# Moving two weight tiles, w_q, six output tiles and the chain of the keys in a decoder layer's prologue and loop

## The chip, the cores and the metric

The kernel runs on all 8 cores of one Trainium2 chip. The time is that of the slowest core, in microseconds (us) on the device. Each core computes 64 of the 512 tokens (2 batches of 256) from start to end; the cores exchange nothing. A run's profile is that of its slowest core, here core 5.

## The reference, cut to what matters

A decoder layer of three sublayers, each followed by a sum with its input and a layer norm:

```
x = layernorm(x + mamba(x))            # in_proj 512 -> gate 8192, x 8192, B 1024, C 1024, dt 128
                                       # conv of 4 taps and silu, scan over 128 heads, gate,
                                       # rms norm over 8 groups, out_proj 8192 -> 512
x = layernorm(x + attention(x, ctx))   # K = rms(rms(ctx) @ Wk.T + bk), Q = rms(x @ Wq.T + bq),
                                       # softmax(Q K.T / sqrt(512)) @ rms(ctx), 512 context rows
x = layernorm(x + ffn(x))              # 4-bit weights with scales and zero points by group:
                                       # silu(x @ w_gate) * (x @ w_up) @ w_down, 1376 wide
```

## The kernel before, in words

There are two programs, each with an instruction list for every engine: `prologue` (L136) and `main` (L670), the loop. The second starts on every engine only when all engines have ended the first, since the first one's buffers are given back between them.

**The prologue** computes what depends on all groups: dt, the 8 pairs of B and C tiles (`project`, L282), the keys of the attention, and tables for the 4-bit weights. Its engines walk over steps p (L360 on TensorE). At step p TensorE projects pair p and multiplies pair p - 3. ScalarE halves pair p + 2 (`halve`, L378: the rounded upper part of a weight tile; GpSimd makes the rest, `low`, L639), for which it waits on the pair's transfer. The keys' chain is laid out by `KEY_LAG`: ScalarE scales w_k at p = KEY_LAG - 1 (L432) and squares context rows at KEY_LAG and KEY_LAG + 1 (L412). TensorE projects keys c at p = KEY_LAG + c (L322), projects main tiles 0 and 1 and the first gate at KEY_LAG + 4 (L115 to L117, L124), and transposes the keys from KEY_LAG + 5 on (L334). VectorE adds the bias (L498) at KEY_LAG + 1 + c, scales the keys (L505) at KEY_LAG + 4 + c, and in between splits the scale tables (L582 to L590), takes the zero points apart (L595, L598) and expands group numbers (L553 to L575). GpSimd takes roots (L652) and the main tiles' low halves (L646).

SyncE issues nearly every transfer, in the order written. In the prologue it ends with main tiles 0 to 4, two tiles of decays (L240), then main tiles 5 and 6 (L246), which wait for GpSimd's low half of a tile (`lo_done`) and for the first gate product (`g_mm`), then w_q (L248), and then four stores of the tables to device memory (L251, L252, L254, L255), whose landing it waits for (L257).

**The loop** has 64 tiles of 128 channels, one a step, and 22 steps more. Step p projects tile p in three products of halves (L115 to L117) and, each second step, a pair of gates (L124). ScalarE halves tile p + 2 (L1093), takes the first tap and the silu, and at two of eight steps the exponentials of decays (L1119, L1121). VectorE does the taps (L131) and the weighting (L1214). The weight tiles (512 KB: x and gate) lie in a ring of 5 slots. SyncE (L800 on) walks over n: tile n is issued when its slot is free, that is when GpSimd has taken tile n - 5 (`w_lo`) and its gate product is done (`g_mm`). Output tiles o (256 KB, ring of 6) are issued at n = OUT_LOAD + o = 22 + o; the product that uses tile 0 stands at step 22. The packed gate and up weights (`q_gu`, four broadcast loads of 344 KB) are issued at the steps of `GU_LOADS` and wait for the loop's fourth expansion on VectorE (`hot`, L1327, step 10). The tables come back at n = 10 (L813), and are first used at step 13. w_q is used only behind the loop, but one semaphore counts it together with q_gu.

Of the kernel before, what the change touches and what calls it, by code (L numbers as in the profile page):

```python
# [22 lines left out]
HEADS, HEAD_DIM, GROUPS, TAPS = 128, 64, 8, 4  # L23
INTER = HEADS * HEAD_DIM
TILES = INTER // P
# [18 lines left out]
MASKED = -1.0e30  # L44
LN_EPS, GATE_EPS, RMS_EPS = 1e-5, 1e-5, 1e-6
OUT_LAG = 22
OUT_LOAD = 22
LOOP = 7
LOOP_STEP = 13
GU_STEPS = (66, 67, 69, 71, 73, 74, 75, 77, 78, 79, 80)  # L50
GROUP_STEPS = (2, 3, 6, 10)
GU_LOADS, TABLE_LOAD = (19, 22, 25, 28), 10
AHEAD = 2
EARLY_GATE = 1
TAPPED = 1
W_RING, O_RING, HALVES, CS_RING, X_BANKS, XS_RING = 5, 6, 3, 4, 3, 4
# [28 lines left out]
def reach(eng, sem, value):  # L85

    if value > 0:
        eng.wait_ge(sem, value)
# [17 lines left out]
def scale_rows(i):  # L106

    ch, kt, half = i // (2 * KT), i // 2 % KT, i % 2
    at, n = GU_COLS[ch % 2]
    return FF * (ch // 2) + FH * half + at, n, kt  # L110
# [25 lines left out]
def prologue(nc, dram, K, banks, sem):  # L136
# [35 lines left out]
    ld = {n: sem("p_ld_" + n) for n in "w_dt xt first wk scan ctx rows feat idx tab late".split()}  # L172
    pair_bank, bank_cb, bank_k, bank_kt = banks[0:3], (banks[3], banks[7]), (banks[4], banks[6]), (banks[5], banks[4])
    bank_dt, bank_tok = banks[2], banks[5]
    KEY_LAG = 5
    STEPS = KEY_LAG + KT + 6
    late = ("late", "x_tok", "shift_gu", "shift_dn", "group_dn")
    C_AT = COLS
# [2 lines left out]
    def on(p, lag, count):  # L181

        return p - lag if 0 <= p - lag < count else None

    with nc.Block() as block:  # L185
        @block.sync
        def _(sp):
            def load(dst, name, to):
                sp.dma_start(dst[:], dram[name]).then_inc(ld[to], 16)

            def load_pair(g):
                reach(sp, S["mm"], g - W_RING + 1)
                sp.dma_start(K["raw_w"][:, g % W_RING, :], dram["w_pair"][g]).then_inc(K["ld_w"][g % W_RING], 16)

            load(raw_dt, "w_dt", "w_dt")
            load(xt, "xt", "xt")
            load_pair(0)
            load(K["first"], "first", "first")
            load_pair(1)
            load(scan, "scan", "scan")  # L200
            for g in range(2, W_RING):
                load_pair(g)
            load(wk, "wk_t", "wk")
            load_pair(5)
            load(ctx_t, "ctx_t", "ctx")
            sp.wait_ge(S["dt_v"], 6)
            sp.dma_start(dram["cs_rows"], cs[:, COLS - OWN:]).then_inc(S["rows_out"], 16)
            sp.wait_ge(S["tab"], 3)
            sp.dma_start(sc[0:rows_gu, 0:cols_gu], dram["sc_gu"]).then_inc(ld["tab"], 16)
            sp.dma_start(sc[:, cols_gu:], dram["sc_dn"]).then_inc(ld["tab"], 16)  # L210
            sp.dma_start(qz[0:rows_gu, 0:cols_gu // PACK], dram["qz_gu"]).then_inc(ld["tab"], 16)
            sp.dma_start(qz[:, cols_gu // PACK:], dram["qz_dn"]).then_inc(ld["tab"], 16)
            load_pair(6)
            load(K["feat"], "ctx_tok", "feat")
            for n, name in enumerate(("bk", "kn_w", "qn_w")):
                sp.dma_start(rows[:, n, :], dram[name].partition_broadcast(P)).then_inc(ld["rows"], 16)
            load(idx_gu, "gi_gu", "idx")
            load(idx_kg, "gi_kg", "idx")
            load(number, "number", "idx")
            sp.dma_start(idx_t[:], dram["gi_gu_t"].partition_broadcast(TAB * GU_GROUPS)).then_inc(ld["idx"], 16)  # L220
            load(group_gu, "group_gu", "idx")
            load_pair(7)

            def load_main(n):
                sp.wait_ge(S["mm"], n + GROUPS - W_RING + 1)
                sp.dma_start(K["raw_w"][:, (n + GROUPS) % W_RING, :], dram["w_main"][n])\
                    .then_inc(K["ld_w"][(n + GROUPS) % W_RING], 16)

            load_main(0)
            load_main(1)  # L230
            for name in late:
                load(K[name], name, "late")
            load_main(2)
            sp.dma_start(K["idx_dn"], dram["gi_dn"].partition_broadcast(TAB * DN_GROUPS)).then_inc(K["ld_groups"], 16)
            load_main(3)
            load_main(4)
            sp.dma_start(K["fn_row"][:], dram["fn_w"].partition_broadcast(P)).then_inc(K["ld_fn"], 16)
            sp.wait_ge(S["rows_out"], 16)
            for q in range(2):
                sp.dma_start(K["csb"][:, q, :, :].rearrange("p h t -> p (h t)"),  # L240
                             dram["cs_rows"][QH * q:QH * q + QH].rearrange("h t -> (h t)").partition_broadcast(P))\
                    .then_inc(K["ld_cs"][q], 16)
            for n in range(W_RING, W_RING + AHEAD):
                sp.wait_ge(K["lo_done"], n - W_RING + 1)
                sp.wait_ge(K["g_mm"], 1)
                sp.dma_start(K["raw_w"][:, (n + GROUPS) % W_RING, :], dram["w_main"][n])\  # L246
                    .then_inc(K["ld_w"][(n + GROUPS) % W_RING], 16)
            sp.dma_start(K["wq"][:], dram["wq_t"]).then_inc(K["ld_late"], 16)  # L248
            flat = lambda name, a, c: dram[name].rearrange("(a g) n -> a (g n)", a=a).rearrange("a (p c) -> p a c", c=c)
            sp.wait_ge(S["tab"], 8)  # L250
            sp.dma_start(flat("t_gu", TAB, cols_gu), parts_sc[0:rows_gu, :, 0:cols_gu]).then_inc(K["t_out"], 16)  # L251
            sp.dma_start(flat("t_dn", TAB, cols_dn), parts_sc[:, :, cols_gu:]).then_inc(K["t_out"], 16)  # L252
            sp.wait_ge(S["zs"], PACK + 1)
            sp.dma_start(flat("z_gu", 1, cols_gu), zero[0:rows_gu, 0:cols_gu].unsqueeze(1)).then_inc(K["t_out"], 16)  # L254
            sp.dma_start(flat("z_dn", 1, cols_dn), zero[:, cols_gu:].unsqueeze(1)).then_inc(K["t_out"], 16)  # L255
            sp.wait_ge(ld["late"], 16 * len(late))
            sp.wait_ge(K["t_out"], 16 * 4)  # L257

        @block.tensor
        def _(pe):  # L260
# [99 lines left out]
            for p in range(STEPS):  # L360
# [4 lines left out]
                if on(p, 3, GROUPS) is not None:  # L365
                    products(p - 3)
                if on(p, KEY_LAG + 5, KT) is not None:
                    transpose_keys(p - KEY_LAG - 5)
                if on(p, KEY_LAG, KT) is not None:
                    project_keys(p - KEY_LAG)  # L370
                if on(p, KEY_LAG + 4, AHEAD) is not None:
                    project_main(p - KEY_LAG - 4)
# [297 lines left out]
def main(nc, dram, K, banks, sem):  # L670
# [27 lines left out]
    for i in range(4 * 2 * KT):  # L698
        n = scale_rows(i)[1]
# [26 lines left out]
    ld_w, raw_w = K["ld_w"], K["raw_w"]  # L726
# [4 lines left out]
    def slot(n):  # L731

        return (n + GROUPS) % W_RING

    def at(p, lag, every=1):

        n = p - lag
        return n // every if n >= 0 and n % every == 0 and n < TILES else None
# [40 lines left out]
    with nc.Block() as block:  # L779
        @block.sync  # L780
        def _(sp):
# [16 lines left out]
                             .broadcast_to([m // PACK, PACK, HID])).then_inc(ld_q[f >= LOOP], 16)  # L798

            for n in range(RAW_FIRST + OUT_LOAD):  # L800
                if W_RING + AHEAD <= n < TILES:
                    sp.wait_ge(S["w_lo"], n - W_RING + 1)
                    sp.wait_ge(S["g_mm"], (n - W_RING) // 2 + 1)
                    sp.dma_start(raw_w[:, slot(n), :], dram["w_main"][n]).then_inc(ld_w[slot(n)], 16)
                o = at(n, OUT_LOAD)
                if o is not None:
                    reach(sp, S["o_mm"], o - O_RING + 1)
                    sp.dma_start(raw_o[:, o % O_RING, :], dram["w_out"][o]).then_inc(ld_o[o % O_RING], 16)

                if n == TABLE_LOAD:  # L810
                    sp.wait_ge(K["t_out"], 16 * 4)
                    for to, name in ((K["tab_gu"], "t_gu"), (K["tab_dn"][:], "t_dn"), (K["zs_gu"][:], "z_gu"), (K["sz_dn"][:], "z_dn")):
                        sp.dma_start(to, dram[name]).then_inc(K["ld_tab"], 16)  # L813
                if n in GU_LOADS:
                    sp.wait_ge(S["hot"], len(GROUP_STEPS))
                    rows = HID // PACK // len(GU_LOADS)
                    row = rows * GU_LOADS.index(n)
                    sp.dma_start(K["q_gu"][2 * row:2 * (row + rows), :], dram["q_gu"][row:row + rows].unsqueeze(1)
                                 .broadcast_to([rows, 2, 2 * FF])).then_inc(K["ld_late"], 16)
                if n % QUAD == QUAD - 1 and 2 <= (n + 1) // QUAD < QUADS:  # L820
                    load_decays((n + 1) // QUAD)
                if (n - LOOP_STEP) % PER_GROUP == 1 and 0 <= (n - LOOP_STEP) // PER_GROUP < LOOP:
                    load_down((n - LOOP_STEP) // PER_GROUP)
                if n % PER_GROUP == 4 and 0 <= n // PER_GROUP < N_DN - LOOP:
                    load_down(LOOP + n // PER_GROUP)
# [793 lines left out]
```

## Time and profile before

| | us |
|---|---|
| median of 3 runs (376.4 to 379.13) | 376.94 |
| the profiled execution | 376.34 |
| its span on core 5, the slowest | 374.6 |
| spans of the cores 0 to 7 | 371.1, 370.2, 362.9, 367.9, 368.0, 374.6, 367.5, 370.9 |
| halving of pair 7 starts, cores 0 to 7 | 40.0, 38.5, 35.1, 39.4, 40.5, 42.5, 36.2, 39.4 |
| first ScalarE instruction of the loop, cores 0 to 7 | 73.0, 70.0, 69.7, 71.6, 72.1, 75.2, 69.2, 71.9 |
| TensorE busy | 333.4 (89%) |
| VectorE, ScalarE, GpSimd busy | 259.1, 200.8, 133.3 |

Busy shares are averages over stages. The prologue lasts from 0 to 75 us on core 5, the loop's 64 tiles to about 285, the attention and the feed-forward net to the end. What a change of one stage is worth is read there.

### The profile page before, as it was taken

What the parts mean: (1) busy time and instruction counts of PE and PEld (TensorE: products, weight loads), DVE (VectorE), ACT (ScalarE), POOL (GpSimd) and SP (SyncE); (2) the same over time, 40 slices, a digit from 0 to 9 for tenths busy, and PEclk for the clock granted to TensorE, in tenths of its full rate; (3) what the DMA queues carried; (4) which work ended last, traced back from release to release, by engine and by line L of the source; (5) the groups of instructions that cost most, each with busy time, mean ns of one, the idle gap of its engine ahead of it and who ended that gap; (6) DMA issues with size and microseconds to landing.
All of it is one profiled execution on the core that took longest, in us unless ns stands there. A gap on an engine that the chain in (4) does not pass through costs nothing.

```text
span 374.6 us, 8025 instructions; the slowest of 8 cores (362.9 to 374.6 us)
## 1 busy us (share of the span) xinstructions
PE 333.4 (89%) x2783; PEld 239.8 (64%) x2783; DVE 259.1 (69%) x610; ACT 200.8 (54%) x441; POOL 133.3 (36%) x128
## 2 busy tenths in 40 slices
PE   7995987196997998999999999999999988899983
PEld 3992745085885985787877877777775443555430
DVE  3572198267885978778878869879778698763422
ACT  3764435168686795488587596695794000122010
POOL 0521217055444734544635734735641010000000
PEclk9996999868998998999999999999999999899998
DMA  7999981576874999998998896896936900000000
GB/s 190 326 317 135 282 201 50 191 143 171 234 240 136 243 267 307 267 252 300 270 284 258 282 303 208 278 318 214 304 98 164 342 3 2 1 2 0 2 0 14
DMA packets 28074, 71.17 MB, mean 190 GB/s; under 512 B 5013, under 2 KB 5343, under 8 KB 27391
## 3 DMA queue, kind: packets, MB, share of 16 engines
q1 hardware_dynamic: 28035, 70.67, 65.3%
q8 instruction: 23, 0.38, 0.4%
q14 instruction: 16, 0.13, 0.1%
HBM read 70.33 MB, written 0.33 MB: 189 GB/s over the span
## 4 chain that ended last, share of the span: by engine, by line
PE 56%; issue 11%; ACT 6%; DVE 6%; DVEq 0%; POOLq 0%; POOL 0%; ACTq 0%
PE bank L115 10%; PE bank L124 7%; PE bank L117 7%; PE bank L116 7%; PE bank L908 7%; PE bank L885 6%; PE bank L870 2%; PE bank L979 2%; PE bank L871 2%; PE bank L863 1%; PE bank L933 1%; DVE under L1310 1%; ACT L1115 1%; PE bank L1006 1%; ACT v L1098 1%
## 5 line engine op out<-in xcount | busy, mean ns | idle before, releaser
L1445 POOL TENSOR_TENSOR w_lo<-raw_w,w_hi 128x512 fp32r<-128x512 f32 x61 | 79.4, 1302 | 106.5 <-ACT w_hi L1093 106.5
L131 DVE SCALAR_TENSOR_TENSOR v<-bank,first,v 128x256 f32<-128x256 f32 x192 | 91.9, 479 | 34.4 <-ACT v L1098 32.6
L115 PE MATMUL bank<-x_hi,w_hi 128*128 128x260 f32 x256 | 80.5, 314 | 2.4 <-ACT w_hi L386 1.7
L117 PE MATMUL bank<-x_hi,w_lo 128*128 128x260 f32 x256 | 74.0, 289 | 0.0
L116 PE MATMUL bank<-x_lo,w_hi 128*128 128x260 f32 x256 | 73.9, 288 | 0.0
L115 PEld LDWEIGHTS bank<-x_hi,w_hi 128*128 128x128 f32 x256 | 49.9, 195 | 23.5 <-issue 15.6
L1098 ACT ACTIVATE v<-bank,first 128x256 f32<-128x256 f32 x62 | 34.9, 562 | 48.2 <-PE bank L117 48.2
L116 PEld LDWEIGHTS bank<-x_lo,w_hi 128*128 128x128 f32 x256 | 49.9, 195 | 0.0
L117 PEld LDWEIGHTS bank<-x_hi,w_lo 128*128 128x128 f32 x256 | 49.8, 195 | 0.0
L124 PE MATMUL bank<-raw_w,late 128*64 128x128 f32 x512 | 36.2, 286 | 7.6 <-PEq L185 7.6
L1093 ACT ACTIVATE w_hi<-raw_w 128x512 fp32r<-128x512 f32 x61 | 37.8, 619 | 6.8 <-PEq L185 6.8
L124 PEld LDWEIGHTS bank<-raw_w,late 128*64 128x64 f32 x512 | 29.6, 144 | 8.2 <-issue 7.9
L908 PE MATMUL bank<-m_raw_o,m_yw 128*64 128x512 f32 x108 | 29.3, 597 | 0.0
L1115 ACT ACTIVATE m_xs<-v 128x256 f32<-128x256 f32 x64 | 26.3, 411 | 3.0 <-DVE v L131 2.9
L1214 DVE TENSOR_TENSOR m_x_dt<-bank,w_tok 128x256 f32<-128x256 f32 x64 | 26.5, 414 | 0.0
L870 PE MATMUL bank<-first,m_xs 128*128 128x128 f32 x64 | 18.1, 283 | 7.8 <-DVE m_x_dt L1214 7.4
L641 POOL TENSOR_TENSOR p_s_lo<-raw_w,p_s_hi 128x512 fp32r<-128x512 f32 x8 | 10.6, 1324 | 33.5 <-ACT p_s_hi L381 33.5
L885 PE MATMUL bank<-m_m_own,m_x_dt 128*64 128x64 f32 x256 | 22.2, 249 | 0.1
L1108 ACT ACTIVATE m_xd<-m_xs,late 128x64 f32<-128x64 f32 x64 | 21.7, 340 | 0.0
L322 PE MATMUL bank<-p_wk,p_ctx_t 128*128 128x512 f32 x32 | 16.7, 671 | 5.5 <-ACT p_wk L432 4.6
L885 PEld LDWEIGHTS bank<-m_m_own,m_x_dt 128*64 128x64 f32 x256 | 13.3, 137 | 11.4 <-issue 11.0
L1481 POOL TENSOR_TENSOR m_rln<-m_var,first 64x1 f32<-64x1 f32 x3 | 1.6, 541 | 51.9 <-DVE m_var L1371 51.9
(225 smaller groups left out, 625.4 us busy)
## 6 DMA issues: line engine op xcount, KB each, us to landing
raw_w<-in_w_main SPq DMA_DIRECT2D x64, 512.0 KB, 7.4
m_raw_o<-in_w_out SPq DMA_DIRECT2D x54, 256.0 KB, 6.8
raw_w<-in_w_pair SPq DMA_DIRECT2D x8, 512.0 KB, 9.7
csb<-cs_rows SPq DMA_DIRECT2D x16, 256.0 KB, 6.8
m_w_dn<-in_q_dn SPq DMA_DIRECT2D x10, 256.0 KB, 7.1
raw_w<-in_w_out SPq DMA_DIRECT2D x5, 512.0 KB, 7.8
q_gu<-in_q_gu SPq DMA_DIRECT2D x4, 344.0 KB, 11.8
p_wk<-in_wk_t SPq DMA_DIRECT2D x1, 1024.0 KB, 14.3
```

Of the source, the lines that this page charges most:

```text
L115: nc.tensor.matmul(out, w_hi, x_hi, start=first, stop=False)
L116: nc.tensor.matmul(out, w_hi, x_lo, start=False, stop=False)
L117: return nc.tensor.matmul(out, w_lo, x_hi, start=False, stop=last)
L124: ins = nc.tensor.matmul(out[n * OWN:n * OWN + OWN, :], x_own[:, kt, :], w[:, kt * P:kt * P + P], start=(kt == 0), stop=(kt == KT - 1), sk ...
L131: return nc.vector.scalar_tensor_tensor(out=v[:, 0:n], in0=pre[:, PAD - lag:PAD - lag + n], scalar=conv_w[:, col, TAPS - 1 - lag:TAPS - la ...
L885: ins = nc.tensor.matmul(bank_y[hs, o:o + OWN], x_dt[:, n % 3, s, hs], m[:, q % CS_RING, 2 * t + u, :], start=(s == 0), stop=(s == 1), ski ...
L908: nc.tensor.matmul(bank_acc[half:half + OWN, :], yw[:, g % 2, t, :], raw_out(n), start=(n < 2), stop=(n >= TILES - 2), skip_group_check=Tr ...
L1093: nc.scalar.activation(w_hi[:, n % HALVES, :], raw_w[:, slot(n), HID:], ACT.Copy).then_inc(S["w_hi"], 1)
L1098: nc.scalar.activation(v[:, n % 3, :], x_bank[n % X_BANKS][:, PAD:COLS], ACT.Identity, bias=K["conv_b"][:, n:n + 1], scale=K["conv_w"][:, ...
L1115: nc.scalar.activation(xs[:, n % XS_RING, :], v[:, n % 3, :], ACT.Silu).then_inc(S["silu"], 1)
L1214: nc.vector.tensor_tensor(x_dt[:, n % 3].rearrange("p s (u c) -> p s u c", u=2), bank_tr[:, 0:2 * P].rearrange("p (s u c) -> p s u c", s=2 ...
L1445: nc.gpsimd.tensor_tensor(w_lo[:, n % HALVES, :], raw_w[:, slot(n), HID:], w_hi[:, n % HALVES, :].bitcast(F32), ALU.subtract).then_inc(S[" ...
```

## The change

Four edits. `KEY_LAG` goes from 5 to 6: all steps of the keys' chain and of the tables that hang on it come one step later, and the prologue has 16 steps instead of 15. Main tiles 5 and 6 and w_q are issued by the loop's SyncE program (tile 5 at n = 5, tile 6 and w_q at n = 6), not by the prologue's. Output tiles 0 to 5 are issued at n = 9 to 14 instead of 22 to 27; the others stay. The four loads of `q_gu` go from n = 19, 22, 25, 28 to n = 16, 18, 20, 22.

```
-OUT_LOAD = 22
+OUT_FIRST, OUT_LOAD = 9, 22
-GU_LOADS, TABLE_LOAD = (19, 22, 25, 28), 10
+GU_LOADS, TABLE_LOAD = (16, 18, 20, 22), 10
-    KEY_LAG = 5
+    KEY_LAG = 6
...
-            for n in range(W_RING, W_RING + AHEAD):
-                sp.wait_ge(K["lo_done"], n - W_RING + 1)
-                sp.wait_ge(K["g_mm"], 1)
-                sp.dma_start(K["raw_w"][:, (n + GROUPS) % W_RING, :], dram["w_main"][n])\
-                    .then_inc(K["ld_w"][(n + GROUPS) % W_RING], 16)
-            sp.dma_start(K["wq"][:], dram["wq_t"]).then_inc(K["ld_late"], 16)
...
-                if W_RING + AHEAD <= n < TILES:
+                if W_RING <= n < TILES:
                     sp.wait_ge(S["w_lo"], n - W_RING + 1)
                     sp.wait_ge(S["g_mm"], (n - W_RING) // 2 + 1)
                     sp.dma_start(raw_w[:, slot(n), :], dram["w_main"][n]).then_inc(ld_w[slot(n)], 16)
-                o = at(n, OUT_LOAD)
+                if n == W_RING + 1:
+                    sp.dma_start(K["wq"][:], dram["wq_t"]).then_inc(K["ld_late"], 16)
+                o = at(n, OUT_FIRST) if n < OUT_FIRST + O_RING else at(n, OUT_LOAD) if n >= OUT_LOAD + O_RING else None
```

## Rows read from the trace of the kernel before

**Rows 1.** The page, core 5: TensorE's busy tenths in 40 slices.

```profile
PE   7995987196997998999999999999999988899983
```

**Rows 2.** Waits of SyncE's queue: line, awaited: us in total, times, longest.

```profile
SPq L245 <- PE bank L124: 12.4, 1, 12.4
...
SPq L257 <- DMA z_dn<-p_zero: 2.4, 1, 2.4
```

**Rows 3.** Order of time of SyncE, 60 to 80 us: start, duration, line, transfer.

```profile
61.50 0.81 SPq L246 DMA_DIRECT2D raw_w<-in_w_main  x2
62.35 0.42 SPq L248 DMA_DIRECT2D wq<-in_wq_t  x1
...
64.28 6.96 SPq L252 DMA_DIRECT2D t_dn<-p_parts_sc  x1
...
71.76 0.50 SPq L255 DMA_DIRECT2D z_dn<-p_zero  x1
75.08 0.62 SPq L797 DMA_DIRECT2D m_w_dn<-in_q_dn  x1
```

**Rows 4.** The tile wq: from its issue to its landing.

```profile
DMA to landing us min/median/max: 9.1/9.1/9.1
```

**Rows 5.** Order of time of ScalarE and TensorE around the hand-over.

```profile
67.09 1.26 ACT L470 ACTIVATE k_t<-bank 128x512 f32<-128x512 f32 x2 [0.87 <-PE bank L334]
...
75.27 1.98 PE L124 MATMUL bank<-raw_w,late 128*64 128x128 f32 x16 [7.55 <-PEq L185]
```

**Rows 6.** Order of time of ScalarE, 28 to 45 us.

```profile
30.30 2.57 ACT L432 ACTIVATE p_wk<-p_wk,first 128x512 f32<-128x512 f32 x4
42.53 0.63 ACT L381 ACTIVATE p_s_hi<-raw_w 128x512 fp32r<-128x512 f32 x1 [9.67 <-DMA raw_w<-in_w_pair]
...
44.17 0.62 ACT L412 ACTIVATE w_gu<-feat 128x512 f32<-128x512 f32 x1
```

**Rows 7.** Order of time of TensorE, 18 to 49 us: keys 0 and 1.

```profile
32.92 5.74 PE L322 MATMUL bank<-p_wk,p_ctx_t 128*128 128x512 f32 x8 [4.62 <-ACT p_wk L432]
...
41.23 3.65 PE L322 MATMUL bank<-p_wk,p_ctx_t 128*128 128x512 f32 x8
```

**Rows 8.** Order of time of VectorE, 54 to 76 us.

```profile
56.14 0.73 DVE L498 SCALAR_TENSOR_TENSOR w_gu<-bank,rr_f,p_rows 128x512 f32<-128x512 f32 x1
...
61.59 0.73 DVE L498 SCALAR_TENSOR_TENSOR w_gu<-bank,rr_f,p_rows 128x512 f32<-128x512 f32 x1
...
65.59 1.42 DVE L505 SCALAR_TENSOR_TENSOR w_gu<-w_gu,p_rr_k,p_rows 128x512 f32<-128x512 f32 x2 [1.43 <-POOL p_rr_k L652]
```

**Rows 9.** Core 2, ScalarE: halving of pair 7, first instruction of the loop.

```profile
35.13 0.63 ACT L381 ACTIVATE p_s_hi<-raw_w 128x512 fp32r<-128x512 f32 x1 [3.17 <-DMA raw_w<-in_w_pair]
...
69.72 0.63 ACT L1093 ACTIVATE w_hi<-raw_w 128x512 fp32r<-128x512 f32 x1 [7.58 <-PEq L185]
```

**Rows 10.** Windows (busy of PE, PEld, DVE, ACT, POOL; clock, DMA share, GB/s), then ScalarE.

```profile
76.00:78.00 2.00, 2.00 (x16) 1.67 (x13) 1.93 (x5) 0.99 (x3) 1.96 (x2) 0.50 0.29 85
...
80.18 0.57 ACT L1098 ACTIVATE v<-bank,first 128x256 f32<-128x256 f32 x1 [2.52 <-PE bank L117]
...
91.12 0.62 ACT L1093 ACTIVATE w_hi<-raw_w 128x512 fp32r<-128x512 f32 x1
```

**Rows 11.** Windows of core 5; then core 0, ScalarE's waits from 75 us on.

```profile
75.00:100.00 25.00, 21.68 (x177) 19.56 (x178) 18.45 (x35) 17.22 (x37) 12.50 (x10) 0.80 0.72 175
100.00:125.00 25.00, 22.68 (x237) 19.41 (x236) 19.54 (x42) 19.22 (x43) 11.25 (x10) 0.93 0.66 193
125.00:150.00 25.00, 23.18 (x215) 18.55 (x215) 20.77 (x47) 18.28 (x41) 13.70 (x13) 0.93 1.02 287
...
ACT w_hi L1093 <- DMA raw_w<-in_w_main: 14.5, 10, 2.9
```

**Rows 12.** Order of time around step 16: SyncE, then VectorE's fourth expansion.

```profile
104.80 14.24 SPq L804 DMA_DIRECT2D raw_w<-in_w_main  x4
...
105.81 0.91 DVE L1327 SCALAR_TENSOR_TENSOR hot_dn<-q_gu,group_dn,hot_dn 30x688 bf16<-30x688 bf16 x1
```

## The prediction

> **What bounds the kernel now.** I read the page's busy slices first [rows 1]. TensorE works in nine of ten slices, with one hole: slice 8 (65.6 to 75 us) has a tenth. That hole lies between the two programs, the prologue and the loop. The waits of SyncE say who holds it [rows 2]: L245 stood 12.4 us until the first gate product, L257 stood 2.4 us until z_dn had landed. SyncE's order of time shows why this is late [rows 3]: only at 61.50 could it issue tiles 5 and 6, then w_q, and behind them the four table stores. t_dn's issue took 6.96 us, ending at 71.24, just before w_q landed (62.35 + 9.1 = 71.45, [rows 4]). The last store was issued at 71.76, and the loop starts at 75.08. Meanwhile the other engines were done: ScalarE's last copy ended at 67.09 + 1.26 = 68.35, and TensorE waited 7.55 us [rows 5]. So the hand-over is bound by SyncE, by 75.08 - 68.35 = 6.73 us. After it the loop's own order and its engines bound the rest; the shift of its start passes to the end.
>
> **Part 1, the stores come out sooner.** Tiles 5, 6 and w_q (0.5 + 0.5 + 1.0 MB) leave the prologue. SyncE then waits for no gate product there: its stores wait for VectorE's splits and zero points alone. This takes the 6.73 us away if nothing else becomes late. What is late next is the prologue's own arithmetic, and the other edit makes that later.
>
> **Part 2, KEY_LAG 6.** It moves no work in or out, but on each queue it moves the chain behind another step. On ScalarE the four scalings of w_k stand at p = 4 today (30.30 to about 32.9). At p = 5 they stand behind the halving of pair 7, which waits for its transfer until 42.53 [rows 6]. After that come 1.64 us of work (to 44.17, where the squares start today), then the scalings, 2.62 us by today's distance from 30.30 to TensorE's start at 32.92 [rows 6, 7]. So the keys' first product starts at 44.17 + 2.62 = 46.8 instead of 32.92. TensorE may run pair 6 in between (it no longer stands behind the keys), but pair 7 stands behind the keys.
> From there in today's durations [rows 7]: keys 0, one pair and its products take 41.23 - 32.92 = 8.31, to 55.1. Keys 1 takes 3.65 and the products between about 0.25: to 59.0. Keys 2: to 62.65. The bias of keys 2, at 56.14 today, therefore starts at 62.65, 6.5 us later [rows 8]. Behind it VectorE does what it does today (5.45 us until the bias of keys 3 at 61.59), so the end of the arithmetic, 68.35 - 56.14 = 12.2 us behind that bias, comes at 74.85. Against this, today VectorE stands 1.43 us for GpSimd's root, queued there behind the third main tile's low half. With the chain later that half is out of the way: 73.4. The hand-over costs 0.4 us (75.08 less 71.76 + 0.50 + 2.4). The loop would start at 73.8 to 75.25; I take the middle, 74.5: 0.6 us sooner. Above that stand two bounds. Keys 0 took 5.74 us after a wait of 4.62, against 3.65 for keys 1; after a wait of some 14 us it could be 2 x 3.65 = 7.3, which is 1.6 more and gives 76.8. And t_dn's issue might cost 7 us of its own: today the stores took from the end of w_q's issue (62.77) to the loop's start 12.3 us; behind the splits, done a cast after the bias of keys 2 (63.4), the same gives 75.7. The last load of the prologue's ring, main tile 4, waits for pair 7's product and so is issued only at about 55, as are the two decay loads behind it; they have 19 us to 74.5 and cost nothing (without that cover, a landing like w_q's 9.1).
> The wait for pair 7 is what differs between cores: core 2 had it at 35.13 and started the loop at 69.7 [rows 9]. The same chain gives 74.5 - 7.4 = 67.1 there. Today late cores are partly forgiven; after the change each microsecond of pair 7 counts fully.
> TensorE's clock: after the wait of 7.55 us it is granted 0.50 (1.2 GHz) at 76 to 78 us [rows 10]. The Trainium skill, "TensorE: Matmul & The Clock Gate", in its part on the HAM clock gate, says that an idle engine falls to 1.2 GHz; by that rule keys 0 also runs slow after its 14 us wait, which speaks against KEY_LAG 6 and would put the sum at 1.6 us more. The trace agrees as far as rows 10 go.
>
> **Part 3, the start of the loop.** Without the 7.55 us wait the clock may stay at 2.4 GHz. ScalarE's first tap of tile 2 came at 80.18, 5.1 us behind the start; had TensorE's 4.9 of these (from 75.27) all been at 0.5, 2.45 us are won; nothing, if the last transposes' gaps put the clock down too. But w_q now stands ahead of tiles 7 and 8. From the loop's start there are queued: q_dn 0.25, tiles 5 and 6, w_q, tile 7, decays 0.25, tile 8: 3.5 MiB, 3.67 MB. At the 287 GB/s that a full queue moved [rows 11] that is 12.8 us, plus 2.4 for landing: 15.2 behind the start. By scaling today's 2.0 MiB in 71.45 - 61.50 = 9.95 us it is 17.4. Tile 8 is halved 16.0 us behind the start (91.12, [rows 10]). So between no stall and 1.4 us, and a faster start eats its own gain. I take -0.8, nearer the queue's rate, with -2.45 and +1.4 as ends.
> The Trainium skill, "DMA: Bandwidth & Descriptors", section Specifications, gives about 358 GB/s of HBM per core. As an estimate with it tile 8 would be in after 10.3 + 2.4 us and the whole 2.45 would be kept.
>
> **Part 4, the output tiles and q_gu.** Six loads of 256 KB move from steps 22 to 27 to steps 9 to 14, and q_gu's four of 344 KB (broadcast) from 19 to 28 to 16 to 22. The queue is full at 125 to 150 (share 1.02) and was at 0.72 and 0.66 in the 50 us before [rows 11]: the same bytes move from a full stretch to a half-free one. What it is worth: on core 5 nothing waits for these loads, so 0. On core 0 ScalarE stood 14.5 us in ten waits for tiles, the longest 2.9, yet that core was faster by 3.5 us, so it is no gain for the slowest. The new place of the first q_gu load makes SyncE wait at step 16 for VectorE's fourth expansion (ends 106.72) when it comes there at about 105.2 [rows 12]. That is 1.5 us, and behind it is queued only tile 17, which has no use before tile 16's; 0. The output loads 0 and 1 now go ahead of the tables' four small loads: 0.9 us each on a table first used steps later, 0.
>
> **Sum.** Core 5: -0.6 (start) - 0.8 (loop start) + 0 = -1.4. Its span of 374.6 becomes 373.2; the profiled execution took 376.34, 1.74 more than the span, so 374.9. That execution lies 0.60 under the median of the runs, 376.94; against the median 375.5.
>
> **Rivals.**
> *Faster:* pair 7's late landing is core 5's bad luck in this execution, and the cores that set the time are like core 2 or between. Start 67.1 against 69.7 is -2.6, and with the warm clock -2.45, that is -5.1: 371.9. For it: the seven other cores had the pair 2 to 7.4 us sooner. Against: the time is the slowest of eight, and someone is late in each run. Chance 0.22.
> *Slower:* w_q and the output tiles starve the tile ring. In 75 to 100 us core 5 moved 175 GB/s, 4.4 MB of the 7.2 that 287 GB/s allow. The change adds w_q and two tiles, 2.1 MB, and 1.6 MB of output tiles: 8.1. The 0.9 MB too many are 3.2 us of lateness, with tile 8's 1.4 it is 4.6: 381.5 by the median. It decides if the queue moves under 324 GB/s there and the ring's slack is under 3.2 us. For it: the share was 0.72 there, so tiles had a nearly free queue. Against: core 5 had no wait for a tile even at share 1.02. Chance 0.18.
> *It does not do what it says:* t_dn's issue is slow by itself, the hand-over stays with SyncE: start 75.7, clock low again, 377.6. Chance 0.15. The end of t_dn's issue beside w_q's landing speaks against.
> The forecast itself: 0.45.
>
> **The numbers.** 375.5 us. The forecast's own range: start 73.8 to 76.8, loop -2.45 to +1.4: 373.2 to 380.0. For 8 in 10 the range reaches to the faster rival and leaves out most of the slower: 371.5 to 380.5. A change of this kernel under 1% (3.8 us) can't be told from none by a measurement like this. Faster by more than that (under 373.2): the faster rival and nothing of the forecast, 0.22. Slower (over 380.7): 0.18. Within: 0.60.
>
> **What would show it.** In the new profile: ScalarE's w_k scalings directly behind the wait for pair 7, some 13 us of idle TensorE ahead of the first keys product, the last product of the prologue 5 to 6 us later than today, and t_dn's issue under 1.5 us. TensorE's hole at the hand-over under 2 us. TensorE's clock in the loop's first 4 us at 1.00. Tile 8's halving about 14 to 17 us behind the start. ScalarE waits for tiles fewer in 125 to 200 us on core 0, and some in the loop's first 30. The prediction is wrong if the loop starts before 71 on the slowest core, or if ScalarE waits over 3 us for tiles ahead of step 15.

## The result and the profile after

The changed kernel takes 381.41 us in the median of 4 runs (380.17 to 385.02), against 377.02 for the kernel before on the same chip: ratio 1.0124, interval 1.0063 to 1.0184. It is slower by about 4.4 us. The forecast was 375.5 with a range up to 380.5, so it missed on the high side; the slower rival had said 381.5. The profiled execution took 380.81. Its spans on cores 0 to 7 are 374.3, 378.9, 377.3, 379.0, 377.5, 370.6, 374.6 and 374.8: core 3 is the slowest, and the rows of after are from it unless said otherwise. A kernel's executions fall into a faster and a slower state; ratios here are of the faster ones alone, medians are of all, and the profiled executions of experiments 6 and 9 were slower ones.

The page comes first: TensorE's busy tenths, what the DMA engines moved, the chain that ended last, and the group of ScalarE's halvings (busy, mean ns, idle before and what ended it). Lines from 245 on stand 4 to 6 lower than in the rows of before.

```profile
PE   6979099868778879999999999999999988799983
...
DMA  7999927088999998899999888998954920000000
...
PE 45%; DMA 12%; issue 12%; DVE 7%; ACT 2%; POOL 1%; SPq 0%; DVEq 0%; POOLq 0%; ACTq 0%
...
L1089 ACT ACTIVATE w_hi<-raw_w 128x512 fp32r<-128x512 f32 x61 | 37.9, 621 | 21.0 <-DMA raw_w<-in_w_main 20.6
```

Against [rows 1] the hole of slice 8 is gone (now an 8), and another stands in slice 5 (37.9 to 47.4 us). Slices 9 to 15 have 6 to 8, where five of these seven were nines. The chain now has 12% of DMA, and ScalarE waits 20.6 us for tiles; core 5 had no such wait before, core 0 had 14.5 [rows 11].

**The prologue.** ScalarE, then TensorE, in order of time (start, duration, line, operation, idle before and what ended it):

```profile
42.32 0.63 ACT L375 ACTIVATE p_s_hi<-raw_w 128x512 fp32r<-128x512 f32 x1 [9.51 <-DMA raw_w<-in_w_pair]
...
43.96 2.55 ACT L426 ACTIVATE p_wk<-p_wk,first 128x512 f32<-128x512 f32 x4
...
46.56 6.34 PE L316 MATMUL bank<-p_wk,p_ctx_t 128*128 128x512 f32 x8 [8.93 <-ACT p_wk L426]
...
55.46 3.65 PE L316 MATMUL bank<-p_wk,p_ctx_t 128*128 128x512 f32 x8
...
74.18 0.60 ACT L464 ACTIVATE k_t<-bank 128x512 f32<-128x512 f32 x1 [0.33 <-PE bank L328]
75.11 0.63 ACT L1089 ACTIVATE w_hi<-raw_w 128x512 fp32r<-128x512 f32 x1 [0.33 <-PEq L185]
```

The scalings stand 1.64 us behind the halving of pair 7, the keys begin 4.24 us behind it, and the loop starts at 75.11, 32.8 behind it. It follows 0.33 us behind ScalarE's last copy, where [rows 5] and [rows 3] had 6.73.

**SyncE**, 66 to 87 us, in order of time:

```profile
66.42 0.27 SPq L245 DMA_DIRECT2D t_gu<-p_parts_sc  x1
66.73 0.93 SPq L246 DMA_DIRECT2D t_dn<-p_parts_sc  x1
...
68.20 0.70 SPq L249 DMA_DIRECT2D z_dn<-p_zero  x1
75.05 0.62 SPq L791 DMA_DIRECT2D m_w_dn<-in_q_dn  x1
75.78 0.99 SPq L798 DMA_DIRECT2D raw_w<-in_w_main  x2
76.82 0.73 SPq L800 DMA_DIRECT2D wq<-in_wq_t  x1
77.64 1.63 SPq L798 DMA_DIRECT2D raw_w<-in_w_main  x1
...
85.17 1.85 SPq L804 DMA_DIRECT2D m_raw_o<-in_w_out  x1
```

t_dn's issue takes 0.93 us instead of 6.96 [rows 3], and the last store is out at 68.90, more than 5 us ahead of the end of the arithmetic. SyncE no longer holds the hand-over.

**The loop's start.** TensorE's first transposes, then ScalarE's halvings of tiles 5, 7, 8 and 12:

```profile
75.23 1.09 PE L124 MATMUL bank<-raw_w,late 128*64 128x128 f32 x16 [1.09 <-PEq L185]
...
82.68 0.63 ACT L1089 ACTIVATE w_hi<-raw_w 128x512 fp32r<-128x512 f32 x1 [0.89 <-DMA raw_w<-in_w_main]
...
90.21 0.63 ACT L1089 ACTIVATE w_hi<-raw_w 128x512 fp32r<-128x512 f32 x1 [2.10 <-DMA raw_w<-in_w_main]
...
94.88 0.63 ACT L1089 ACTIVATE w_hi<-raw_w 128x512 fp32r<-128x512 f32 x1 [3.04 <-DMA raw_w<-in_w_main]
...
107.75 0.63 ACT L1089 ACTIVATE w_hi<-raw_w 128x512 fp32r<-128x512 f32 x1 [3.49 <-DMA raw_w<-in_w_main]
```

Sixteen transposes take 1.09 us where they took 1.98 [rows 5]: TensorE starts the loop warm, that is at its full clock. But tile 8 is halved 19.8 us behind the start, not 16.0. The windows say why (busy of PE, PEld, DVE, ACT, POOL, then clock, DMA share, GB/s):

```profile
75.11:77.11 2.00, 1.88 (x23) 1.74 (x24) 1.97 (x4) 1.73 (x4) 1.29 (x1) 1.00 0.00 0
77.11:94.88 17.77, 13.31 (x114) 12.04 (x113) 11.80 (x21) 10.78 (x21) 7.82 (x7) 0.90 0.91 243
75.11:94.88 19.77, 15.19 (x134) 13.78 (x135) 13.76 (x24) 12.51 (x25) 9.11 (x7) 0.91 0.82 218
75.00:79.00 4.00, 3.77 (x39) 3.63 (x40) 3.85 (x7) 2.71 (x7) 3.13 (x3) 1.00 0.34 47
75.00:100.00 25.00, 18.12 (x170) 16.20 (x171) 17.25 (x31) 16.92 (x37) 11.77 (x10) 0.93 0.85 238
100.00:125.00 25.00, 20.55 (x213) 17.52 (x212) 17.67 (x41) 16.79 (x38) 10.57 (x9) 1.00 1.00 254
125.00:150.00 25.00, 20.59 (x220) 17.46 (x221) 19.59 (x44) 18.34 (x41) 13.02 (x13) 1.00 0.99 244
```

The queue's share is 0.85 in the first 25 us and then 0.99 to 1.00 for 50, where [rows 11] had 0.72, 0.66 and 1.02. TensorE is busy for 59.3 of these 75 us against 67.5 in [rows 11]. The clock is as good as before or better, so it is not the cause. The chain in order of time, its three longest pieces of DMA:

```profile
79.95 14.91 DMA raw_w<-in_w_main
...
106.64 16.19 DMA raw_w<-in_w_main
...
127.73 13.47 DMA raw_w<-in_w_main
```

Tiles decide the end for 44.6 us of the stretch up to 141 us. Each of the three takes longer than the page's median from issue to landing (9.2 us, 7.4 before).

**All eight cores** say it more fairly than the slowest. I took from each core's order of time the halving of pair 7, the first instruction of the loop (the start), and SyncE's first issue of a pair of output tiles into the weight tiles' ring, which waits for the low half of tile 59 (called the loop's end here). Means over the eight cores of the profiled execution, in us:

| kernel | start behind pair 7 | loop |
|---|---|---|
| before | 32.6 | 207.3 |
| after | 32.6 | 213.1 |

Pair 7 itself came 1.2 us later on the mean (40.2 against 39.0). The change need not have done that: every edit made here lies behind its load, and over the thirteen profiled kernels its mean runs from 37.3 to 41.1. The part behind the loop is 89 to 93 us in both. So the start moved by nothing relative to its transfer, and the loop lost 5.8 us. The mean span went up by 6.8 us (369.1 to 375.9), the slowest by 4.4: the slowest core of before was the one with the latest pair 7, and its span stood 5.5 us above the mean; that of after stands 3.1 above. Each mean is from one execution, and its eight loops spread (204.2 to 209.3 before, 209.8 to 215.8 after). By that spread a mean of the loop is uncertain by some 0.6 to 0.7 us (an estimate), so a difference near 1 us between two kernels is not told from none.

### The profile page after: what moved, and what is told of

The parts are those of the page before. It is cut to its first block, busy times and chain, and to the rows that moved or that the text cites. A ratio compares the mean times of both kernels' runs of the same rounds, so it can differ in the third digit from the quotient of the medians.

```text
span 379.0 us, 8025 instructions; the slowest of 8 cores (370.6 to 379.0 us)
## 1 busy us (share of the span) xinstructions
PE 332.3 (88%) x2783; PEld 238.6 (63%) x2783; DVE 263.7 (70%) x610; ACT 200.2 (53%) x441; POOL 132.7 (35%) x128
## 4 chain that ended last, share of the span: by engine, by line
PE 45%; DMA 12%; issue 12%; DVE 7%; ACT 2%; POOL 1%; SPq 0%; DVEq 0%; POOLq 0%; ACTq 0%
DMA raw_w<-in_w_main 12%; PE bank L115 7%; PE bank L904 7%; PE bank L124 6%; PE bank L117 5%; PE bank L116 5%; PE bank L881 5%; PE bank L866 2%; PE bank L867 1%; DVE under L1306 1%; PE bank L859 1%; PE bank L1002 1%; POOL w_lo L1441 1%; PE bank L929 1%; DVE raw_w L1306 1%
## 5 line engine op out<-in xcount | busy, mean ns | idle before, releaser
L1441 POOL TENSOR_TENSOR w_lo<-raw_w,w_hi 128x512 fp32r<-128x512 f32 x61 | 80.8, 1325 | 104.1 <-ACT w_hi L1089 104.1
L131 DVE SCALAR_TENSOR_TENSOR v<-bank,first,v 128x256 f32<-128x256 f32 x192 | 92.0, 479 | 34.6 <-ACT v L1094 32.9
L115 PE MATMUL bank<-x_hi,w_hi 128*128 128x260 f32 x256 | 79.1, 309 | 0.0
L117 PE MATMUL bank<-x_hi,w_lo 128*128 128x260 f32 x256 | 72.5, 283 | 0.0
L116 PE MATMUL bank<-x_lo,w_hi 128*128 128x260 f32 x256 | 72.5, 283 | 0.0
L115 PEld LDWEIGHTS bank<-x_hi,w_hi 128*128 128x128 f32 x256 | 48.5, 189 | 20.2 <-issue 14.2
L1094 ACT ACTIVATE v<-bank,first 128x256 f32<-128x256 f32 x62 | 34.6, 558 | 36.5 <-PE bank L117 36.5
L1089 ACT ACTIVATE w_hi<-raw_w 128x512 fp32r<-128x512 f32 x61 | 37.9, 621 | 21.0 <-DMA raw_w<-in_w_main 20.6
L116 PEld LDWEIGHTS bank<-x_lo,w_hi 128*128 128x128 f32 x256 | 48.5, 190 | 0.0
L117 PEld LDWEIGHTS bank<-x_hi,w_lo 128*128 128x128 f32 x256 | 48.4, 189 | 0.0
L124 PE MATMUL bank<-raw_w,late 128*64 128x128 f32 x512 | 34.9, 279 | 8.8 <-issue 6.5
L124 PEld LDWEIGHTS bank<-raw_w,late 128*64 128x64 f32 x512 | 28.5, 140 | 9.8 <-issue 9.7
L131 DVE SCALAR_TENSOR_TENSOR p_v<-bank,first,p_v 128x256 f32<-128x256 f32 (+1 forms) x48 | 14.9, 374 | 12.4 <-ACT p_v L388 12.4
## 6 DMA issues: line engine op xcount, KB each, us to landing
raw_w<-in_w_pair SPq DMA_DIRECT2D x8, 512.0 KB, 10.7
p_wk<-in_wk_t SPq DMA_DIRECT2D x1, 1024.0 KB, 15.6
```

The costliest lines, as they stand in the source:

```text
L115: nc.tensor.matmul(out, w_hi, x_hi, start=first, stop=False)
L116: nc.tensor.matmul(out, w_hi, x_lo, start=False, stop=False)
L117: return nc.tensor.matmul(out, w_lo, x_hi, start=False, stop=last)
L124: ins = nc.tensor.matmul(out[n * OWN:n * OWN + OWN, :], x_own[:, kt, :], w[:, kt * P:kt * P + P], start=(kt == 0), stop=(kt == KT - 1), sk ...
L131: return nc.vector.scalar_tensor_tensor(out=v[:, 0:n], in0=pre[:, PAD - lag:PAD - lag + n], scalar=conv_w[:, col, TAPS - 1 - lag:TAPS - la ...
L1089: nc.scalar.activation(w_hi[:, n % HALVES, :], raw_w[:, slot(n), HID:], ACT.Copy).then_inc(S["w_hi"], 1)
```

## The experiments

Theory A: two separate effects cancel in the prologue (the stores come free, the keys' chain takes it back), and in the loop w_q and the output tiles, now in the first 50 us, make tiles late. The rivals were, by experiment, that the order of the stores is not what bound the hand-over, that the later chain is hidden, that the output tiles cost nothing, or that q_gu's earlier load is to blame. Edits are against the kernel before unless said otherwise; ratios are to the kernel before, on the same chip at the same time.

**1. The move alone.** Tiles 5, 6 and w_q into the loop, all else as before.

```
-            for n in range(W_RING, W_RING + AHEAD): ...   # and the load of wq
-                if W_RING + AHEAD <= n < TILES:
+                if W_RING <= n < TILES:
+                if n == W_RING + 1:
+                    sp.dma_start(K["wq"][:], dram["wq_t"]).then_inc(K["ld_late"], 16)
```

> Of the change only tiles 5 and 6 and w_q issued by the loop; KEY_LAG 5, output tiles and q_gu as before. Theory A (the loop is longer because the transfer queue is overfull in its first 50 us, the keys' lag costs only the start): the loop starts at the end of the arithmetic, 62 to 69 us by core, 5 to 7 us sooner than before; the loop's length grows by 1 to 3 us by w_q ahead of tiles 7 and 8; time 371 to 374. Rival B (taking w_q and the two tiles into the loop costs what the earlier start gives, whatever else is in the queue): loop 6 us longer, time 376 to 378.

Measured: 373.96 against 377.49, ratio 0.9877 (0.9815 to 0.994). The start comes 26.7 us behind pair 7 instead of 32.6, the loop takes 209.7. Theory A. The move is a gain; it is worth 5.9 us at the hand-over and loses 2.4 in the loop.

**2. The six output tiles alone.**

```
-                o = at(n, OUT_LOAD)
+                o = at(n, OUT_FIRST) if n < OUT_FIRST + O_RING else at(n, OUT_LOAD) if n >= OUT_LOAD + O_RING else None
```

> Of the change only the six output tiles at steps 9 to 14. Theory A: 1.6 MB more in the loop's first 30 us on a queue that is 0.72 busy there, none of it ahead of tiles 5 to 8: ScalarE's waits for tiles in 85 to 125 us grow, those in 125 to 160 shrink; net 0 to +2, time 377 to 379. Rival B (the output tiles are what starves the ring): +4 to +5, 381 to 382. Rival C (they bring a gain on their own, as the full stretch at 125 to 150 us is relieved): -2, 375.

Measured: 377.43 against 377.49, ratio 0.997 (0.9921 to 1.0019). Start 32.2, loop 208.6. Alone they cost nothing that can be told, as the forecast had it.

**3. The changed kernel with its output tiles back** at steps 22 to 27 (the edit of 2 undone).

> The changed kernel with the output tiles back at steps 22 to 27. Theory A: the loop starts as in the changed kernel (70 to 75 us), its length is 1 to 3 us shorter: 378.5 to 380.5. Rival B (output tiles starve the ring): loop as before the change, 376 to 377. Rival C (output tiles early are a relief): 382 or more.

Measured: 377.25 against 377.49, ratio 1.0019 (0.9978 to 1.0061). Start 32.2, loop 209.1. This is below what theory A expected and just above B's 376 to 377, though the loop is not back at B's "as before the change" (207.3). In the changed kernel the output tiles cost 4.0 us of the loop and 1% of the time (1.0124 against 1.0019), where alone they cost 1.3 and no time. I had expected costs that add. A reason would be that alone these loads take what the queue has free, and that the changed kernel leaves nothing free; that is argued. How much dearer they are is less sure than 4.0 against 1.3 looks: three other pairs of kernels below (each with q_gu moved too) have 2.3 (8 against 4), 2.7 (5 against 1) and 3.4 (6 against 11, KEY_LAG too). In the last pair w_q is not in the first steps at all, so it is not w_q's megabyte alone that makes them dear.

**4. The stores first.** As before, but tiles 5, 6 and w_q are issued behind the four table stores, still in the prologue.

```
             ...   # the four stores of the tables
+            for n in range(W_RING, W_RING + AHEAD): ...
+            sp.dma_start(K["wq"][:], dram["wq_t"]).then_inc(K["ld_late"], 16)
```

> The kernel before with one edit: in the prologue SyncE issues the four table stores ahead of tiles 5, 6 and w_q. Theory A: the stores land by about 64 us, the hand-over is bound by the arithmetic (62 to 69 us by core), tiles 5 and 6 and w_q fly over the hand-over; loop start 5 to 7 us sooner, the loop's length as before plus 0 to 1: time 370 to 373. Rival B (the hand-over's gain is given back in the loop whoever issues the tiles, since the tile ring and the queue set the pace): time 376 to 377.

Measured: 370.89 against 377.49, ratio 0.9818 (0.9738 to 0.9898). Start 26.8, loop 207.3. SyncE of its slowest core, core 3, in order of time:

```profile
52.88 0.26 SPq L245 DMA_DIRECT2D t_gu<-p_parts_sc  x1
53.19 4.35 SPq L246 DMA_DIRECT2D t_dn<-p_parts_sc  x1
...
58.67 0.82 SPq L253 DMA_DIRECT2D raw_w<-in_w_main  x2
59.54 0.42 SPq L255 DMA_DIRECT2D wq<-in_wq_t  x1
64.57 0.60 SPq L797 DMA_DIRECT2D m_w_dn<-in_q_dn  x1
```

Only the order of seven issues is changed, and 1.8% comes of it: the loads go out 5 us ahead of the loop, and the loop is as long as before. Experiment 7 shows that w_q still takes back 1.9 us that the loop could have won.

**5. The changed kernel with KEY_LAG 5.**

```
-    KEY_LAG = 6
+    KEY_LAG = 5
```

> The changed kernel with KEY_LAG 5 again (tiles, w_q, output tiles and q_gu as changed). Theory A (two additive costs: the keys' lag makes the start 6 to 7 us later, the loads in the loop's first 50 us make the loop 4 to 6 us longer): start 64 to 68 us as with the move alone, loop 211 to 215: time 375 to 378. Rival B (the lag costs nothing, since the start is bound by SyncE or by pair 7 either way): 380 to 382.

Measured: 374.4 against 375.28, ratio 0.9951 (0.991 to 0.9992). Start 26.4, loop 212.4. Theory A by start and loop, with the time 0.6 below its range: the later chain costs 6.2 us at the start, and the loop keeps its loss.

**6. The changed kernel with w_q late.**

```
-                if n == W_RING + 1:
+                if n == 52:
                     sp.dma_start(K["wq"][:], dram["wq_t"]).then_inc(K["ld_late"], 16)
```

> The changed kernel with w_q issued at step 52 of the loop instead of step 6. Theory A: 1.0 MB less ahead of tiles 7 and 8 and of the output tiles; the start stays at 70 to 75 us, the loop is 2 to 4 us shorter, time 377 to 379. Rival B (tiles 5 and 6, issued only at the loop's start, are what is late; w_q is behind them and harmless): 380 to 382, ScalarE's first wait for a tile unchanged.

Measured: 378.08 against 375.28, ratio 0.9974 (0.9915 to 1.0034). Start 32.3, loop 209.7. w_q is first used at 326 us in the kernel after; taken out of the first steps it gives the loop 3.4 us back, as theory A had it.

**7. Stores first, and w_q late:** experiment 4 with w_q at n = 52.

> The kernel before with the table stores ahead of tiles 5 and 6 in the prologue and w_q at step 52 of the loop. Theory A: start 64 to 66 us as with the stores first, the loop without w_q in its first 5 us 0 to 2 us shorter: time 369 to 371. Rival B (w_q's 1.0 MB hurts more in the full stretch than over the hand-over): 371 to 373.

Measured: 367.03 against 375.28, ratio 0.978 (0.9738 to 0.9822). Start 26.8, loop 205.4, 1.9 shorter than before; the time is 2.0 us below theory A's range. Its ratio is the lowest of all, clearly faster than both kernels, but its interval overlaps with those of experiments 4 and 11. TensorE and the windows of its slowest core, core 2:

```profile
64.39 1.09 PE L124 MATMUL bank<-raw_w,late 128*64 128x128 f32 x16 [1.20 <-PEq L185]
...
65.00:90.00 25.00, 21.32 (x224) 18.96 (x220) 21.70 (x43) 18.89 (x42) 14.90 (x12) 1.00 0.68 186
90.00:115.00 25.00, 22.33 (x221) 19.15 (x222) 19.57 (x42) 19.00 (x43) 12.55 (x11) 0.93 0.73 213
```

The share of the queue is 0.68 and 0.73 in the 50 us behind the start, and TensorE starts warm (1.09 us for the transposes, clock 1.00).

**8. Stores first, with the output tiles and q_gu early:** experiment 4 with both other edits of the change.

> The stores ahead of tiles 5, 6 and w_q in the prologue, and with them the change's output tiles at steps 9 to 14 and q_gu at 16 to 22. Theory A (the output tiles cost only where tiles 5, 6 and w_q are in the loop's queue as well): as with the stores first alone, 370 to 372. Rival B (they cost 4 us wherever the loop starts early): 374 to 376.

Measured: 369.73 against 375.28, ratio 0.9862 (0.9804 to 0.992). Start 27.0, loop 209.6, 2.3 more than in 4. The time is 0.3 below theory A's range. With the better order of the stores most of the gain stays. The early loads take some of it back by the loop alone; in time, 0.9862 and 0.9818 can't be told apart.

**9. KEY_LAG 6 alone.**

```
-    KEY_LAG = 5
+    KEY_LAG = 6
```

> Of the change only KEY_LAG 6; tiles 5 and 6 and w_q still ahead of the stores in the prologue. Theory A (the lag makes the whole chain behind pair 7 later by 6 to 7 us, and here SyncE's wait for the first gate product is part of it, so nothing hides it): the gate product ends about 7 us later, stores and start too: start 27 + 13 = 39 to 41 us behind pair 7, that is 76 to 82, time 382 to 385. Rival B (the lag is free, as the prologue is bound by the transfers): 375 to 378.

Measured: 386.82 against 379.17, ratio 1.0157 (1.0094 to 1.022). Start 39.9, loop 209.6. SyncE, then TensorE, of its slowest core, core 5:

```profile
69.92 0.81 SPq L246 DMA_DIRECT2D raw_w<-in_w_main  x2
70.78 0.42 SPq L248 DMA_DIRECT2D wq<-in_wq_t  x1
...
72.81 6.68 SPq L252 DMA_DIRECT2D t_dn<-p_parts_sc  x1
...
83.52 1.98 PE L124 MATMUL bank<-raw_w,late 128*64 128x128 f32 x16 [9.34 <-PEq L185]
```

With the stores where they were, the first gate product and all behind it come 8.4 us later than in [rows 3], and nothing is forgiven: 7.3 us at the start on the mean, as theory A had it. The median is above its range, the ratio means some 6 us.

**10. q_gu alone** at steps 16 to 22.

```
-GU_LOADS, TABLE_LOAD = (19, 22, 25, 28), 10
+GU_LOADS, TABLE_LOAD = (16, 18, 20, 22), 10
```

> Of the change only q_gu at steps 16 to 22. Theory A: the four loads move from the full stretch into a half-free one, nothing waits for them: 0 to -1, time 374.5 to 377.5 (as the kernel before on the same chip). Rival B (SyncE's wait at step 16 for VectorE's fourth expansion holds tile 17 and costs): +1 to +3, with ScalarE's wait for tile 17 seen behind step 15.

Measured: 377.0 against 379.17, ratio 0.9942 (0.9895 to 0.9989). Start 32.3, loop 208.3. It costs no time; that it gains is not shown by the loop, which is 1.0 longer. SyncE's wait at step 16 costs nothing that the time shows.

**11. The move alone, with w_q late:** experiment 1 with w_q at n = 52.

> KEY_LAG 5, tiles 5 and 6 issued by the loop, w_q at step 52; output tiles and q_gu as before the change. Theory A (with the move alone the loop was 2.4 us longer on the mean of the cores, by w_q ahead of tiles 7 and 8): the loop is back at 206 to 208 on the mean, start 64 to 68: 368 to 371. Rival B (tiles 5 and 6 issued only at the loop's start are what lengthens it): loop 209 to 210 as with the move alone, 371 to 373, with TensorE idle ahead of the gate product of tiles 4 and 5.

Measured: 371.46 against 379.17, ratio 0.9803 (0.976 to 0.9846). Start 26.9, loop 206.3, 3.4 shorter than in 1: w_q is the part of the move that the loop paid for. The time alone would also fit the rival, 371 to 373; the loop, where it said 209 to 210, decides against it.

**Where in the loop it is lost.** From each core's order of time, how long behind the start tiles 6, 8, 16, 32 and 63 are halved (means of eight cores, us):

| kernel | 6 | 8 | 16 | 32 | 63 |
|---|---|---|---|---|---|
| before | 11.9 | 15.6 | 40.7 | 96.6 | 200.4 |
| after | 10.7 | 18.8 | 47.2 | 101.7 | 206.3 |
| 3, output tiles back | 10.1 | 18.3 | 42.2 | 98.6 | 202.3 |
| 6, w_q late | 10.5 | 15.6 | 43.2 | 98.5 | 202.9 |
| 1, move alone | 10.9 | 18.8 | 42.8 | 99.1 | 202.9 |
| 11, move, w_q late | 11.1 | 15.7 | 39.7 | 96.0 | 199.5 |
| 2, output tiles alone | 12.0 | 15.7 | 43.3 | 97.4 | 201.8 |
| 7, stores first, w_q late | 10.1 | 13.8 | 38.7 | 95.0 | 198.6 |

Between tiles 6 and 8 the kernels with w_q there take 7.9 to 8.2 us, those without 3.7 to 5.1: w_q costs about 3.2 at tile 8, and it stays (after less 6 is 3.2 there and 3.4 at the end; 1 less 11 is 3.1 and 3.4). Between 8 and 16 the output tiles cost: 28.4 us in after against 23.9 in experiment 3. Alone they cost 2.6 at tile 16 too, but 1.8 of that is given back by tile 32; that the queue has less to do later is a likely reason, not tried by itself. In after 1.9 of 5.0 is given back by tile 32, and 4.0 remain at the end. Tile 6 comes 1.2 us sooner in after, and 1.8 in experiment 7, where the gain stays to the end. I put this down to the warm start: in the nine kernels with a short hand-over tile 6 comes 10.1 to 11.1 us behind the start, in the four others (before, 2, 9 and 10) 11.9 to 12.1. No run changes the clock alone.

## Why the prediction was wrong

**Part 1 (the stores come free): right.** t_dn's issue took 0.93 us (said: under 1.5), SyncE was done 5 us ahead of the arithmetic, TensorE's hole at the hand-over was 1.09 (said: under 2), and experiments 1 and 4 show 5.9 and 5.8 us of the 6.73 on the mean of the cores. The third rival, that t_dn's issue is slow by itself, falls.

**Part 2 (KEY_LAG 6): right in mechanism, and the start in its bounds.** The scalings came directly behind pair 7, the keys 4.24 us behind it as worked out. Keys 0 took 6.34 us, 0.6 above the old 5.74 and not the 1.6 of the bound. The start was said to be 32.0 us behind pair 7, with 31.3 to 34.3 as bounds; it was 32.8 on core 3 and 32.6 on the mean. TensorE was idle for 8.93 us ahead of the keys, since pair 6 ran in between; the text allowed for that, but its list of signs said 13, which missed. Experiments 5 and 9 show the price, 6.2 and 7.3 us. Parts 1 and 2 nearly cancel, as the sum had it (-0.6). Also right is that each microsecond of pair 7 now counts fully: over the cores the start stood 31.5 to 34.6 us behind pair 7 before, and 32.1 to 33.1 after. The bound of 1.6 for a slow keys 0 was too high because keys 0 ran at half clock before too. Windows around keys 0, first before, then after:

```profile
33.00:35.00 2.00, 2.00 (x3) 0.97 (x4) 0.00 (x0) 0.00 (x0) 0.00 (x0) 0.50 1.09 56
35.00:37.00 2.00, 2.00 (x3) 0.80 (x3) 0.00 (x0) 0.00 (x0) 0.00 (x0) 0.50 0.82 68
...
46.56:50.00 3.44, 3.44 (x4) 1.50 (x5) 1.15 (x5) 2.38 (x7) 1.11 (x2) 0.50 0.88 238
```

In after the granted clock is 0.50 behind the idle 8.93 us, and keys 0 took 6.34 us where keys 1 took 3.65. The Trainium skill, "TensorE: Matmul & The Clock Gate", Part 1: The HAM clock gate, says that an idle engine falls to 1.2 GHz; the trace agrees.

**Part 3 (the loop's start): the step that failed.** The sum took -0.8 with +1.4 as the bad end. The warm clock was right (1.00 in the first 4 us), though it won 1.2 us by tile 6 and not up to 2.45. The landing of tile 8 was wrong: 19.8 us behind the start on core 3, where I worked out 15.2 and 17.4. On the mean tile 8 is 3.2 us later than before, and 4.4 later than the warm start alone would put it. The term that was mis-sized is the queue's, in bytes and in rate, and the windows above give both. From the start to tile 8's halving it moved 218 GB/s over 19.77 us, 4.3 MB; on the eight cores it was 4.2 to 4.8. My list ended at tile 8 with 3.67 MB, and in the first 2 us nothing moved, so nothing older was in flight: some 0.65 MB issued behind tile 8 moved ahead of its halving, at my rate 2.3 us. And from 77.11 us on the queue moved 243 GB/s, not the 287 of one full stretch of before: 2.7 us for these 4.3 MB. Those first 2.0 us are 0.4 less than my 2.4 for landing. Together that is the missing 4.6. Experiment 6 has the same excess without w_q: 3.4 MB moved on the mean of the cores where 2.6 are on the list. Nor did I price tile 5 (halved 7.6 us behind the start on core 3, with 0.89 us of waiting). The same part weighed a rule: the Trainium skill, "DMA: Bandwidth & Descriptors", Specifications, gives about 358 GB/s of HBM per core. The measurement decides: in the windows of 25 us the full queue moved no more than 287, and the estimate by 358, 12.7 us for tile 8, was the furthest from the 19.8 that it took.

**Part 4 (output tiles): the other step that failed.** The argument, "the same bytes move from a full stretch to a half-free one", priced at 0, holds alone (experiment 2: 1.3 us of loop, no time). It was made against the old shares of 0.72 and 0.66, though Part 3 of the same change had just filled that stretch with w_q and two tiles. In the changed kernel they cost 4.0 us of the loop (experiment 3). The step should have been costed on the queue as the change leaves it. Which of the other edits makes them dear is not isolated: with w_q late the price is still 3.4 (6 against 11). q_gu's and SyncE's waits at 0 were right (experiment 10).

**The rivals.** The slower one, that w_q and the output tiles starve the ring, is what happened. Its price was 1.4 for tile 8 and 3.2 for the bytes too many. It measured 3.4 for w_q and 4.0 for the output tiles, less 1.2 to 1.8 won by the clock; 5.6 to 6.2 against the loop's 5.8. Of its point of decision the rate was met (238 to 254 GB/s, under 324); the slack was not measured by itself, but tiles came late. I gave it 0.18 because core 5 had no wait for a tile at share 1.02. That was read from one core: core 0 of the same execution stood 14.5 us for tiles, core 7 14.1 and core 3 7.1, the other five 0.6 or nothing. After the change all eight stood 14.5 to 21.4. The evidence that slack was short stood in [rows 11], and I had used it only to say that it was no gain for the slowest core. The faster rival fails by the loop alone; its premise, that the slowest core was one with a late pair 7, was right, and the mean of the cores rose by more than the slowest.

## What to carry to other kernels

When two edits put loads into one stretch of a queue, cost the second on the share that the first leaves, not on the old profile: here the same six loads cost no time alone and about 1% in the changed kernel. When you work out when a load lands, count also what is issued behind it: part of that moves first. Stores that someone waits for go ahead of loads that nobody needs yet; swapping the order in place gave 1.8%. Moving a load that is first used some 250 us later out of the crowded stretch shortened the loop by 1.9 to 3.4 us in three pairs of kernels (4 and 7, after and 6, 1 and 11). Read slack for late transfers from all the cores: the slowest may owe its place to something else, and so hide that the others are already waiting.

## What the runs showed of the hardware

A small store's issue on SyncE (t_dn) took 5.75 to 7.69 us on all 32 cores of the four kernels in which w_q and two tiles stand directly ahead of it (before and experiments 2, 9, 10), 0.88 to 0.96 on the eight of after, and 0.86 to 4.96 in experiments 1, 4, 5, 7, 8 and 11, where it is issued at 50 to 58 us, sooner behind the prologue's last tiles. So the issue is slow where large loads were issued just ahead of it; which limit it meets is left open. Second, a full queue does not move one rate: at a share of 1.00 to 1.02 it moved 254 GB/s in after and 287 before, in windows with other mixes of loads. What in the mix sets it was not tried. Third, a tile's load does not have the engines to itself until it has landed: ahead of tile 8's halving 4.2 to 4.8 MB moved on the eight cores of after, where the loads issued from the loop's start up to tile 8's own come to 3.67.
